# A decoder layer on one core: a new order of low parts, statistics and latents in the first stage

**Profiler page.** One profiled execution on the slowest core, in us unless ns is written; L12 is line 12 of the kernel. 1 busy time (PEld: TensorE's weight loads), 2 busy tenths in 40 slices (PEclk: granted clock), 3 DMA queues, 4 the chain that ended last, 5 costly groups with the idle time before them and its releaser, 6 DMA issues.

```text
span 1114.9 us, 19887 instructions
## 1 busy us (share of the span) xinstructions
PE 1077.0 (97%) x6368; PEld 581.8 (52%) x6368; DVE 906.4 (81%) x1868; ACT 536.4 (48%) x1094; POOL 411.4 (37%) x423
## 2 busy tenths in 40 slices
PE   4999998999999999999999999999999999899998
PEld 3976544555555555555555555555555554445554
DVE  6789578988787878788888878788878898888864
ACT  4656366555444545454445445444545462333421
POOL 2049755544343435344343544343535242000000
PEclk9999999999999999999999999999999999989999
DMA  8017246654454455455545554454554489000001
GB/s 313 1 59 254 77 88 142 156 120 119 125 129 113 99 137 139 110 124 123 124 103 122 136 129 96 120 134 113 115 138 117 111 188 271 12 1 39 20 39 57
DMA packets 200865, 128.66 MB, mean 115 GB/s; under 512 B 171376, under 2 KB 173552, under 8 KB 199920
## 3 DMA queue, kind: packets, MB, share of 16 engines
q1 hardware_dynamic: 200816, 128.03, 44.7%
HBM read 68.23 MB, written 17.83 MB: 77 GB/s over the span
## 4 chain that ended last, share of the span: by engine, by line
PE 87%; DVE 7%; ACT 3%; issue 1%; DMA 1%; POOL 1%; SPq 0%; DVEq 0%; ACTq 0%; POOLq 0%
PE ps L1581 82%; PE ps L1832 2%; ACT prob L975 1%; DVE prob L1315 1%; DVE h_b L1106 1%; DVE wo_sb L1106 1%; PE ps L1884 1%; DMA o_t<-in_wdown 1%; PE ps L1595 1%; DVE prob_t L1106 1%; PE ps L1921 0%; PE ps L1867 0%; DVE wq_sb L1106 0%; DVE stats L1114 0%; DVE o_t L1106 0%
## 5 line engine op out<-in xcount | busy, mean ns | idle before, releaser
L712 POOL TENSOR_SCALAR prob<-prob,row_inv 128x128 f32<-128x128 f32 (+3 forms) x256 | 203.4, 813 | 437.8 <-DVE row_inv L1286 437.8
L1581 PE MATMUL ps<-wo_sb,o_t 128*128 128x512 f16 x1536 | 351.3, 379 | 3.6 <-DVE x_sb L1297 3.6
L1581 PE MATMUL ps<-h_b,wq_sb 128*128 128x512 f16 x1524 | 344.0, 382 | 0.0
L975 ACT ACTIVATE prob<-prob,neg_max 128x128 f32<-128x128 f32 (+3 forms) x256 | 140.6, 550 | 220.8 <-DVE neg_max L1321 220.8
L1581 PEld LDWEIGHTS ps<-h_b,wq_sb 128*128 128x128 f16 x1524 | 149.2, 98 | 179.8 <-issue 4.7
L1581 PEld LDWEIGHTS ps<-wo_sb,o_t 128*128 128x128 f16 x1536 | 147.3, 98 | 171.7 <-DVE x_sb L1297 6.3
L1297 DVE SCALAR_TENSOR_TENSOR x_sb<-ps,x_sb 128x512 f32<-128x512 f32 x256 | 174.2, 686 | 53.1 <-PE ps L1581 52.3
L1581 PE MATMUL ps<-prob_t,v_sb 128*128 128x128 f16 (+2 forms) x960 | 115.6, 273 | 6.9 <-DMA prob_t<-prob_s 6.9
L1581 PE MATMUL ps<-k_t,q_t 128*128 128x512 f16 (+3 forms) x768 | 114.8, 299 | 0.5 <-DVE neg_max L1321 0.5
L1315 DVE CUSTOM_DVE_ANT_0 prob<-ps,mask 128x512 f32<-128x512 f32 (+3 forms) x256 | 110.3, 484 | 2.3 <-issue 1.6
L1581 PEld LDWEIGHTS ps<-prob_t,v_sb 128*128 128x128 f16 x960 | 83.1, 98 | 36.6 <-DMA prob_t<-prob_s 7.7
(11 more groups left out here) (142 smaller groups left out, 1178.8 us busy)
## 6 DMA issues: line engine op xcount, KB each, us to landing
wq_in<-in_wq SPq DMA_DIRECT2D x64, 256.0 KB, 3.6
wo_in<-in_wo SPq DMA_DIRECT2D x32, 512.0 KB, 3.9
side_in<-in_ctx SPq DMA_DIRECT2D x16, 512.0 KB, 4.5
kv_parts<-wo_sb SPq DMA_DIRECT2D x7, 1024.0 KB, 5.2
x_sb<-in_x SPq DMA_DIRECT2D x8, 512.0 KB, 9.6
ctx_quantised<-side_out SPq DMA_DIRECT2D x16, 256.0 KB, 2.9
h_b<-ctx_quantised SPq DMA_DIRECT2D x2, 2048.0 KB, 10.8
out<-x_sb SPq DMA_DIRECT2D x8, 512.0 KB, 2.6
```

The lines of the kernel that those rows point to most:

```text
L712: ins = nc.gpsimd.tensor_scalar(at, at, row_inv[:, u % 2, q:q + 1], S_P, ALU.mult, ALU.mult)
L975: ins = nc.scalar.activation(at, at, ACT.Exp, bias=neg_max[:, n % 2, q:q + 1], scale=SOFTMAX, accum_out=row_sum[:, n % 2, q:q + 1])
L1581: ins = nc.tensor.matmul(out_, lhs(i), rhs(j), start=start and n == 0, stop=stop and n == 3 * len(pairs) - 1)
```

**Timings so far.**

- median of 3 runs: 1117.89 us (1117.43 to 1118.46)
- the profiled execution, its time: 1116.66 us
- its span: 1114.9 us
- TensorE (matmul) busy: 1077.0 us, 97%
- VectorE busy: 906.4 us, 81%
- ScalarE busy: 536.4 us, 48%
- GpSimd busy: 411.4 us, 37%

**Computes.**

```python
def reference(x, ctx, Wq, Wk_down, Wv_down, Wk_up, Wv_up, Wo, ...):
    # x: 2 x 512 x 1024 f32 (8 tiles of 128 tokens); ctx: 2 x 1024 x 1024
    h = layernorm(x)
    q = h @ Wq.T                                   # 32 heads of 128
    lat = concat([h @ Wk_down.T, h @ Wv_down.T])   # per kv head 32 + 32 wide, 8 kv heads
    k_cmp, v_cmp = split(lat, 2)                   # each 256 wide
    k, v = k_cmp @ Wk_up.T, v_cmp @ Wv_up.T        # 8 kv heads of 128
    x = x + softmax(causal(q @ k.T * scale)) @ v @ Wo.T
    x = x + fake_quant(layernorm(x)) @ fake_quant(ctx)
    return x + routed_low_rank_ffn(layernorm(x))   # 64 experts of rank 8, top 16
```

**Modification.** In the first stage the calls on ScalarE and VectorE are put in another order. The normalise of tile 0 stands ahead of the first weight split; the parts of tiles 0 and 1 stand ahead of the layer norm of tile 2; the statistics of a tile are cut into two halves with other work between them; the latents of batch 0 are taken as head 0 with tile 4, head 1 with tile 5, heads 2 and 3 with tile 6, instead of 0 with tile 5 and 1, 2, 3 with tile 6. TensorE transposes tiles 2 and 3 ahead of the third and fourth product of the first pair instead of the first and second, and tiles 4 and 5 ahead of the second and third product of the second pair; tiles 6 and 7 stay. No operation is added or taken away.

```diff
         def down_heads(t):
 
-            return (0,) if t == 5 else (1, 2, 3)
+            return {4: (0,), 5: (1,), 6: (2, 3)}.get(t, ())
...
+            ln1_apply(0)
             down_hi(0)
-            for t in range(2):
-                ln1_apply(t)
-            for t in range(TT):
-                if t in (5, 6):
-                    for hp in down_heads(t):
-                        latent_hi(0, hp)
+            ln1_apply(1)
+            columns_hi(0)
+            columns_hi(1)
+            down_hi(1)
+            down_hi(2)
+            ln1_apply(2)
+            down_hi(3)
+            columns_hi(2)
+            ln1_apply(3)
+            columns_hi(3)
+            ln1_apply(4)
+            ln1_apply(5)
+            for t in range(4, TT):
+                for hp in down_heads(t):
+                    latent_hi(0, hp)
                 columns_hi(t)
                 if t + 2 < TT:
                     ln1_apply(t + 2)
-                if t + 1 < DOWN:
-                    down_hi(t + 1)
...
-            def columns_lo(t):
-                for j in range(2):
+            def columns_lo(t, halves=(0, 1)):
+                for j in halves:
                     dve.wait_ge(ht_hi, 2 * t + j + 1)
...
-            turns = {t: ln1_stats(t) for t in range(2)}
-            for t in range(2):
-                ln1_rstd(t, turns[t])
+            def ln1_half(t, j):
+                dve.wait_ge(x_loaded[t], 16)
+                return nc.vector.bn_stats(stats[:, t, j, :], x_sb[:, t, j * HALF:(j + 1) * HALF])
+
+            def ln1_end(t):
+                link(ln1_half(t, 1))
+                return ln_variance(t)
+
+            ln1_half(0, 0)
+            turns = {0: ln1_end(0)}
+            ln1_half(1, 0)
+            ln1_rstd(0, turns[0])
+            turns[1] = ln1_end(1)
+            ln1_rstd(1, turns[1])
             down_lo(0)
-            turns[2] = ln1_stats(2)
-            for t in range(TT):
-                if t in (5, 6):
-                    for hp in down_heads(t):
-                        latent_lo(0, hp)
+            ln1_half(2, 0)
+            columns_lo(0)
+            columns_lo(1)
+            down_lo(1)
+            turns[2] = ln1_end(2)
+            ln1_half(3, 0)
+            ln1_rstd(2, turns[2])
+            down_lo(2)
+            turns[3] = ln1_end(3)
+            ln1_half(4, 0)
+            ln1_rstd(3, turns[3])
+            columns_lo(2)
+            down_lo(3)
+            turns[4] = ln1_end(4)
+            columns_lo(3, (0,))
+            ln1_rstd(4, turns[4])
+            columns_lo(3, (1,))
+            turns[5] = ln1_stats(5)
+            turns[6] = ln1_stats(6)
+            ln1_rstd(5, turns[5])
+            for t in range(4, TT):
+                for hp in down_heads(t):
+                    latent_lo(0, hp)
                 columns_lo(t)
                 if t + 2 < TT:
                     ln1_rstd(t + 2, turns[t + 2])
-                if t + 1 < DOWN:
-                    down_lo(t + 1)
                 if t + 3 < TT:
                     turns[t + 3] = ln1_stats(t + 3)
...
                 for hp in range(DOWN):
-                    if hp < 2 and 2 * pair + 2 + hp < TT:
-                        columns(2 * pair + 2 + hp)
+                    first = max(0, 2 - pair)
+                    if 0 <= hp - first < 2 and 2 * pair + 2 + hp - first < TT:
+                        columns(2 * pair + 2 + hp - first)
                     if hp == 0:
                         pe.wait_ge(ht_lo, 4 * (pair + 1))
```

**Effect.** About level: a run takes 0.17% less time than it did.

The kernel after takes 1115.69 us (median of 14 runs, 1114.59 to 1119.55), the kernel before 1117.92 us (median of 14, 1115.99 to 1119.65). The ratio is 0.9983, with a 95% interval of 0.9975 to 0.9991: 1.9 us less by the ratio. It was measured a second time, beside other runs of the kernel before: 1115.92 us (9 runs) against 1118.44 us, ratio 0.9977 (0.9967 to 0.9987).

What follows compares the result with a forecast made beforehand. Small steps on ScalarE and VectorE, then TensorE, bound the first 70 us; VectorE bounds keys and values. 6.4 - 3.4 - 0.6 = 2.4 us, plus half of 1 us: 2.9 off 1117.9, so 1115.0 us, range 1112.3 to 1117.3.

Steps and rivals of the forecast that it cites:

- An earlier start by 6.4 us: First down product: with low part of tile 1 no longer behind tile 2's layer norm, starts about 14.4 us, not 20.85.
- A wait of 3.4 us for the low part of tile 5: Third pair of tiles: TensorE could begin at 42.3 us, but the low parts of tile 5 come about 45.7.
- a nearly full queue of VectorE: First stage, after the earlier start: VectorE's queue of low parts, statistics and latents is nearly full; no size given.
- two engines in series: Latent heads taken singly: 1.53 us on ScalarE, then 1.73 us on VectorE, with the next tile's normalise behind.
- further 0.6 us of smaller waits: First stage: smaller waits, not itemised, subtract 0.6 us from the gain of the earlier start.
- The clock behind that wait: Third pair's first product, after TensorE's wait: the sum held no term for a slower clock there.
- Up to 1 us from a faster clock of the first product: First down product: probably slow at 5.22 us against 2.6; a faster clock would give up to 1 us more.
- The gain passes the stage of keys and values: Keys and values, bound by VectorE, start from the last latent, so that stage and the rest move as a whole.
- the stage end 2.4 us earlier: Down projection: last product ends at about 67.5 us instead of 69.9, from 6.4 - 3.4 - 0.6.
- half a microsecond more for a faster start: Total: half of the up to 1 us from a faster first product, added to 2.4 to give 2.9 us.
- 0.27: Whole kernel: chance given to a time within 0.2% of the kernel before.
- 0.66: Whole kernel: chance given to a time faster by over 0.2%.

**Why the prediction was right.**

**Main cause.** The stage meant here is the first one, up to the last product of the down projection. The change starts the first down product 6.37 us earlier (14.48 us instead of 20.85) and gives 5.1 us of it back before the first stage ends: 2.95 us in a wait of TensorE ahead of the third pair of tiles, 1.74 us in the slow clock behind that wait (a product of 4.36 us instead of 2.62), and 0.4 us of small terms. The stage ends 1.26 us earlier in one profile and 2.32 us earlier in a second; the ratio of the times, 0.9983 and 0.9977, is worth 1.9 and 2.6 us.

The sum of the first profile, by its chain: -6.37 (start), +0.87 (tile 2 is now turned behind the first product, before it was turned ahead of it), -0.40 (the first two products 7.44 us instead of 5.22 + 2.62), +2.95 (wait), +1.74 (slow product), +0.10 (a slower transposition), -0.16 (a wait that before had) = -1.27 us.

**An earlier start by 6.4 us: right.** The first product was forecast at 14.4 us and came at 14.48. Before, the queues served tile 2, the next weights and tile 3's statistics ahead of the low part of tile 1 (chain of before):

```profile
14.52 1.24 ACT prob L831
15.76 0.95 ACT wo_sb L748
...
16.74 1.23 DVE wo_sb L1106
17.97 1.21 DVE stats L1114 x2
...
19.59 1.21 DVE h_b L1106 x2
```

**A wait of 3.4 us for the low part of tile 5: right in kind and size.** It was forecast from 42.3 to 45.7 us; it began at 42.0 us and ended at 44.95, 2.95 us long. Taking the latents one head at a time sets it: with the latents alone put back in their old places the wait shrank to 0.23 us, a wait of 1.57 us for head 1 came instead, and the stage ended at 65.70 us, 2.94 us earlier (the kernel took 1114.08 us). The same new places in the otherwise old kernel made the stage end 1.74 us later and the time 1120.37 us, ratio 1.0027. It is the alternation and not the amount of work: with only the scale and normalise of tile 6 (and the statistics of tile 7) moved ahead of the first head, all latents still one at a time, the wait was 0.48 us and the kernel took 1114.18 us, ratio 0.9965 (0.9953 to 0.9977). So of the two reasons in the forecast, a nearly full queue of VectorE and two engines in series, only the second held at this place: from 32.5 to 45 us VectorE was busy for 8.19 of 12.5 us. The forecast's further 0.6 us of smaller waits had no single source; the small terms of the sum above come to 0.4 us (the transposition of tile 2 adds 0.87, the first two products take 0.40 less, the others 0.06 less).

**The clock behind that wait: missed.** The sum let the product behind the wait run at full speed. After TensorE had stood for 2.95 us the granted clock was 0.74 from 45 to 47 us, 0.50 from 47 to 49 us (1.2 GHz, the lower of the two levels; the upper is 2.4) and 0.90 from 49 to 51 us. Two profiles of the change show the slow product (4.36 and 4.37 us), two with the wait filled by repeated transpositions show none (2.79 and 2.79 us, clock 1.00 from 45 to 52 us). So the standing still costs 1.6 us on top of itself. This agrees with what the Trainium skill, "TensorE: Matmul & The Clock Gate", says under "Part 1: The HAM clock gate": the throttled state is the default, and activity releases it.

**Up to 1 us from a faster clock of the first product: right, as far as a second profile shows it.** There the first two products took 5.3 us instead of 7.44, and the low part of tile 5 came 1.0 us earlier (43.94 us instead of 44.90), not 2.1, since from 16 us on the chain runs through VectorE's queue. That the clock is the cause is inferred: 11 matmuls ran from 16 to 18 us in the slow case and 21 in the fast one, while the granted clock reads 1.00 in both. The Trainium skill, "TensorE: Matmul & The Clock Gate", "Part 1: The HAM clock gate", says that the point at which the clock changes varies from run to run. The runs agree, as far as the matmuls' rate shows it: the first two products of the six profiles with the new start took from 5.3 to 8.34 us.

**The gain passes the stage of keys and values: right.** That stage is bound by VectorE, busy for all of 90 to 110 us in both kernels, and starts from the last latent. At its end the long run of TensorE that carries the main loop starts 1.60 us earlier than before (182.11 against 183.71 us), and with the latents put back, where the first stage ended 4.20 us earlier than before, it starts 4.14 us earlier.

**The total: 1115.0 us forecast, 1115.69 measured, in the range of 1112.3 to 1117.3.** The forecast had the stage end 2.4 us earlier, and half a microsecond more for a faster start. In the first profile it ended 1.26 us earlier: the slow product cost 1.74 us that the sum lacked, against a wait 0.45 us and small terms 0.2 us shorter than forecast. In the second profile it ended 2.32 us earlier, near the forecast, and that is partly luck: the slow product cost 1.75 us there too, and first products 2.5 us shorter than before (5.3 us against 5.22 + 2.62) made up for it. The gain of 0.17% lies just within the 0.2% to which 0.27 had been given, and not beyond it, where 0.66 had been put. The second measurement, 0.23%, lies beyond; the intervals of both hold 0.2%.

**What stays open.** That the standing still lowered the clock is shown for this place by filling the wait; that each execution has the drop is seen in two profiles, not in all. Why after a wait of 2.41 or 2.42 us near 926 us the next product takes 5.35 us in some profiles and about 7 us in others is open: five profiles of eight show 5.35, three show 6.94 to 7.04, the change itself both. The first profile of the change lost all its lead there, 1.59 us, and another 1.50 us near 990 us (both profiles stand at the same point at 989.04 and 989.05 us, and at a later common point at 996.00 and 994.50 us); this is why the profiled execution of after is the longer one. In two further profiles the main loop was 1.68 us longer. Losses of this kind are as large as the effects compared here and can cover them in the medians; how often each comes is not known. With the wait filled the first stage ended 1.59 and 0.98 us earlier than in the plain change, and the times show neither a gain nor its absence.

**What to carry to other kernels.**

An operation that two engines do one after the other (high part on one, low part on the other) costs both of them the sum when it stands ahead of a step that goes back and forth between the same two; move such a step ahead of it (the stage ended 3.17 us earlier here), or move some of the operations behind it (2.94 us). When an earlier start is worth 6 us, follow each queue to the next point where the bottleneck engine needs an input, and count a wait of about 3 us on TensorE as up to 1.7 us more than its length, as both waits of 2.95 and 3.10 us did here. Differences of 1 to 2 us in 1100 are better read from a point of the chain near the change than from the end.

**What the runs showed that was not expected.**

- A TensorE wait of 2.95 or 3.10 us was followed by a product at 4.36 or 4.37 us instead of 2.62. With 2.6 us of transpositions that do nothing new in that place, the product took 2.79 us.
- The first products took times that differed by 3 us between executions with the same start: two products took 5.3, 6.96, 7.15, 7.44, 7.51 and 8.34 us. The granted clock reads 1.00 there in all of them.
- Behind one and the same wait of 2.4 us near 926 us the clock was down in three profiles of eight, and a product took 6.94 to 7.04 us instead of 5.35. Ahead of the main loop, waits of 2.27 and 2.28 us were followed by a lower clock and a loss of 1.68 us, waits of 0.85 to 2.13 us in the six other profiles were not.
